# Loading an adjacency matrix in pieces of 2048 columns instead of 1024

## The edit

The ring has four pieces of 2048 columns in the same memory. One transfer takes one row tile by 2048 columns, and a piece is 8 transfers with one semaphore. TensorE waits for a whole piece before the first of its 8 units, and GpSimd waits until all 8 units are transposed before it loads the piece again. The last piece of the last block is loaded in two halves of 1024 columns, 4 transfers each, with a semaphore of its own for each half. In GpSimd's program the loads of a piece stand together.

```diff
-        slot_in = [sem(f"slot_in{i}") for i in range(SUPERS)]
+        slot_in = [sem(f"slot_in{i}") for i in range(SUPERS // 2)]
+        last_in = [sem(f"last_in{i}") for i in range(2)]
...
+        WIDES, WCOLS = SUPERS // 2, 2 * SCOLS
+
+        def pieces_of(w):
+
+            return edges[:, 2 * w:2 * w + 2].rearrange("p s g c n -> p (s g c n)").rearrange("p (k n) -> p k n", k=TILES)
...
-            def load(b, v, pairs_of=range(GTILES)):
-                for g in pairs_of:
-                    pool.dma_start(edges[:, v, g], adj_rows[:, b, g * PAIR:(g + 1) * PAIR, v * SCOLS:(v + 1) * SCOLS]
-                                   ).then_inc(slot_in[v], 16)
-
-            def loads(b, supers):
-                for v in supers:
-                    pool.wait_ge(turn_done, (b - 1) * UNITS + (v + 1) * SUB)
-                    load(b, v)
+            def load(b, w, tiles=range(TILES)):
+
+                for k in tiles:
+                    pool.dma_start(pieces_of(w)[:, k], adj_rows[:, b, k, w * WCOLS:(w + 1) * WCOLS]
+                                   ).then_inc(slot_in[w], 16)
+
+            def load_last(v):
+
+                h = v % 2 * SCOLS
+                for g in range(GTILES):
+                    pool.dma_start(pieces_of(WIDES - 1)[:, g * PAIR:(g + 1) * PAIR, h:h + SCOLS],
+                                   adj_rows[:, NB - 1, g * PAIR:(g + 1) * PAIR, v * SCOLS:(v + 1) * SCOLS]
+                                   ).then_inc(last_in[v % 2], 16)
+
+            def loads(b, wides):
+                for w in wides:
+                    if b == NB - 1 and w == WIDES - 1:
+                        for v in (2 * w, 2 * w + 1):
+                            pool.wait_ge(turn_done, (b - 1) * UNITS + (w + 1) * 2 * SUB)
+                            load_last(v)
+                    else:
+                        pool.wait_ge(turn_done, (b - 1) * UNITS + (w + 1) * 2 * SUB)
+                        load(b, w)
...
             pool_part(6)
-            loads(1, (0,))
             pool_rest(6)
             pool_part(7)
-            loads(1, (1,))
+            loads(1, (0,))
             pool_rest(7)
-            loads(1, range(2, SUPERS))
+            loads(1, range(1, WIDES))
...
                 combine(b - 2)
-                loads(b, (1, 2))
+                loads(b, (1,))
                 if b == H_BLOCK + 1:
                     add_chunks()
                 else:
                     attend(b - 2)
-                loads(b, range(3, SUPERS))
+                loads(b, range(2, WIDES))
...
-                    if w == 0:
-                        pe.wait_ge(slot_in[v], (b + 1) * 16 * GTILES)
+                    if b == NB - 1 and v // 2 == WIDES - 1:
+                        if w == 0:
+                            pe.wait_ge(last_in[v % 2], 16 * GTILES)
+                    elif w == 0 and v % 2 == 0:
+                        pe.wait_ge(slot_in[v // 2], (b + 1) * 16 * TILES)
```

More of the change, by code:

```diff
@@ L541, in _ @@
             load(0, 0)
-            load(0, 1)
             pool.memset(ident[:], 0.0).then_inc(ident_zero, 1)
@@ L551, in _ @@
             prods(1)
-            load(0, 2)
+            load(0, 1, range(GTILES))
             prods(2)
             prods(3)
-            load(0, 3)
+            load(0, 1, range(GTILES, TILES))
             prods_s(0)
             prods_s(1)
-            load(0, 4)
+            load(0, 2, range(GTILES))
             prods_s(2)
             prods_s(3)
-            load(0, 5)
+            load(0, 2, range(GTILES, TILES))
             pool.wait_ge(one_ready, 2)
@@ L565, in _ @@
             pool_rest(2)
-            load(0, 6)
+            load(0, 3, range(GTILES))
             pool_part(4)
-            load(0, 7)
+            load(0, 3, range(GTILES, TILES))
             pool_rest(4)
             pool_part(6)
-            loads(1, (0,))
             pool_rest(6)
             pool_part(7)
-            loads(1, (1,))
+            loads(1, (0,))
             pool_rest(7)
-            loads(1, range(2, SUPERS))
+            loads(1, range(1, WIDES))
             pool.wait_ge(coef_ready, 4)
@@ L694, in turn @@
                     ins = pe.transpose(turned[:, u % TURN_RING, k * P:(k + 1) * P],
-                                       edges[:, v, k // PAIR, k % PAIR, :].bitcast(BF16)[:, w:w + SUB * (P - 1) + 1:SUB],
+                                       pieces_of(v // 2)[:, k, v % 2 * SCOLS:(v % 2 + 1) * SCOLS].bitcast(BF16)[
+                                           :, w:w + SUB * (P - 1) + 1:SUB],
                                        ident_b[:])
```

## What the kernel has to compute

```python
def _L0_gnn_ref(h, adj, a):
    D = h.shape[1]                       # 64; h is 8192 x 64
    wh1 = h @ a[:D, :]
    wh2 = h @ a[D:, :]
    e = wh1 + wh2.T
    e = jnp.where(e > 0, e, 0.2 * e)
    scores = jnp.where(adj > 0, e, -9000000000000000.0)
    attention = jax.nn.softmax(scores, axis=1)
    return jax.nn.relu(attention @ h)

h = jnp.maximum(_layernorm(x, axis=-1), 0.0)
x = x + _L0_gnn_ref(h, adj, L0_gnn_a)
```

## Baseline

| | before |
|---|---|
| device time, median of 3 (lowest to highest), us | 694.0 (693.07 to 694.2) |
| device time of the profiled execution, us | 692.76 |
| its span, us | 691.0 |
| PE (TensorE matmul) busy, us | 607.5 (88%) |
| ACT (ScalarE) busy, us | 576.5 (83%) |
| DVE (VectorE) busy, us | 555.6 (80%) |
| POOL (GpSimd) busy, us | 327.7 (47%) |
| DMA, written | 75.00 MB, mean 109 GB/s |
| HBM read | 272.70 MB, 398 GB/s over the span |
| mean granted TensorE clock, share of full | 0.992 |

### Its profile

One profiled execution on the slowest core, in us unless ns is written; L12 is line 12 of the kernel. 1 busy time (PEld: TensorE's weight loads), 2 busy tenths in 40 slices (PEclk: granted clock), 3 DMA queues, 4 the chain that ended last, 5 costly groups with the idle time before them and its releaser, 6 DMA issues.

```text
span 691.0 us, 23354 instructions
## 1 busy us (share of the span) xinstructions
PE 607.5 (88%) x10437; PEld 602.8 (87%) x10437; DVE 555.6 (80%) x900; ACT 576.5 (83%) x585; POOL 327.7 (47%) x363
## 2 busy tenths in 40 slices
PE   0107999999999999999999999999989998999893
PEld 0007999999999999999999999999989898898893
DVE  6696999888886988888887888788867776777776
ACT  5107899999996999799997999799969987799850
POOL 3988995349832935375226533464227423411000
PEclk9999999999999999999999999999999999999997
DMA  9999999999999999999999999999999999999930
GB/s 176 105 116 107 107 107 107 107 107 107 107 108 107 115 121 107 128 107 107 126 110 107 107 107 128 107 107 108 128 107 107 107 109 126 107 107 107 128 32 17
DMA packets 73270, 75.00 MB, mean 109 GB/s; under 512 B 4432, under 2 KB 70096, under 8 KB 73168
## 3 DMA queue, kind: packets, MB, share of 16 engines
q0 software_dynamic: 69632, 67.13, 103.3%
q1 hardware_dynamic: 3536, 6.36, 2.8%
HBM read 272.70 MB, written 2.10 MB: 398 GB/s over the span
## 4 chain that ended last, share of the span: by engine, by line
PE 82%; DVE 6%; ACT 4%; issue 3%; POOL 2%; DMA 2%; SPq 0%; DVEq 0%; ACTq 0%
PE acc L707 64%; PE turned L694 16%; ACT work L647 3%; DMA h<-in_x 2%; PE acc L758 1%; POOL last L531 1%; DVE s_raw L807 1%; DVE work L886 1%; DVE seen L890 1%; POOL edges L451 0%; DVE quo L816 0%; DVE last L946 0%; DVE neg_t L822 0%; ACT val L622 0%; DVE quo L817 0%
## 5 line engine op out<-in xcount | busy, mean ns | idle before, releaser
L647 ACT ACTIVATE work<-s_row,t 128x1024 int8<-128x1024 f32 x512 | 540.1, 1163 | 15.4 <-DVE work L886 11.6
L707 PE MATMUL acc<-val,work 128*128 128x130 f16 x8192 | 518.0, 220 | 0.0
L707 PEld LDWEIGHTS acc<-val,work 128*128 128x128 fp8e5 x8192 | 484.9, 97 | 0.0
L451 POOL DMA_DIRECT2D edges<-in_adj x256 | 184.3, 723 | 247.0 <-PE turned L694 193.1
L885 DVE TENSOR_TENSOR work<-turned,work 128x512 int32<-128x512 int32 x256 | 176.5, 689 | 109.4 <-PE turned L694 109.1
L694 PE MATMUL turned<-ident_b,edges 128*128 128x128 bf16 x2048 | 162.9, 220 | 42.6 <-DMA edges<-in_adj 19.9
L890 DVE TENSOR_TENSOR seen<-turned,seen 128x512 int32<-128x512 int32 x256 | 175.0, 684 | 0.0
L886 DVE SCALAR_TENSOR_TENSOR work<-work,turned 128x512 int32<-128x512 int32 x256 | 173.3, 677 | 0.0
L694 PEld LDWEIGHTS turned<-ident_b,edges 128*128 128x128 bf16 x2048 | 132.2, 114 | 46.1 <-issue 23.7
L667 ACT ACTIVATE last<-acc 128x390 f32<-128x390 f32 (+1 forms) x42 | 15.5, 477 | 22.1 <-PE acc L707 22.1
L463 POOL TENSOR_TENSOR last<-last,coef 128x2080 f32<-128x2080 f32 x7 | 25.8, 3687 | 4.5 <-ACT last L667 4.3
(11 more groups left out here) (103 smaller groups left out, 187.1 us busy)
## 6 DMA issues: line engine op xcount, KB each, us to landing
edges<-in_adj POOLq DMA_DIRECT2D x256, 256.0 KB, 42.4
h<-in_x SPq DMA_DIRECT2D x4, 512.0 KB, 6.4
last<-in_x SPq DMA_DIRECT2D x8, 256.0 KB, 8.5
out<-last SPq DMA_DIRECT2D x8, 256.0 KB, 6.1
a_b<-in_L_gnn_a SPq DMA_DIRECT2D x1, 64.0 KB, 12.7
```

Of the source, the lines that this page charges most:

```text
L451: pool.dma_start(edges[:, v, g], adj_rows[:, b, g * PAIR:(g + 1) * PAIR, v * SCOLS:(v + 1) * SCOLS]).then_inc(slot_in[v], 16)
L647: ins = act.activation(side[:, :, c], s_row[:, b * ROWS:(b + 1) * ROWS], ACT.Sign, bias=t[:, chunk:chunk + 1], scale=1.0)
L707: ins = pe.matmul(acc[:, bank, o:o + 2 * W], mask[:, k * P:(k + 1) * P, c], (val1, val2)[m][:, u * PAIR + c, :], start=u == 0 and c == 0 a ...
```

## Expected

The prediction took the matrix transfers to bound the kernel. It summed 694.0 - 4 (larger packets) + 7.9 (tail) + 1.5 (empty queue) to about 699 us, with 690 to 706 in 8 cases of 10.

## On the chip

New time over old: 1.0118, so slower.

| | before | after |
|---|---|---|
| device time, median, us | 693.8 | 702.11 (701.32 to 702.54) |
| ratio, 95% interval | | 1.0118 [1.0103, 1.0133] |
| span of the profiled execution, us | 691.0 | 700.7 |
| packets of the load queue | 69632 | 37888 |
| one load issued on GpSimd, mean ns | 723 | 567 |

What follows compares the result with a forecast made beforehand.

Steps and rivals of the forecast that it cites:

- The tail: At the kernel's end: the last unit follows the last byte by about 17 us instead of 9.2, 7.9 us more.
- VectorE's stall: Combining on GpSimd moves behind 8 units instead of 4 and may stall VectorE, hidden while the transfers bound; no us given.
- Larger packets: In the matrix transfers, 627 us in all: halving the packets of almost all saves 0 to 10 us, 4 as a guess.
- The empty queue: At the first reload, moved behind more of GpSimd's work: the load queue may be empty for some us, 1.5 in the sum.

## Looking back

### Why the prediction was right in its direction and in what it missed

The main cause of the 8.3 us is not one thing but two limits of nearly equal height, either of which alone keeps the kernel at about 702 us. First, TensorE may begin the last whole piece of 2048 columns only when all of it has landed, at 645.6 us, and has 16 units of 2.29 us left from there. Second, VectorE's waits for GpSimd make TensorE late, so that it comes to that piece at 646.8 us. With GpSimd's sums (`combine`) moved ahead of the block's first load, and nothing else changed, the kernel took 703.9 us; with the last two pieces loaded in halves of 1024 columns, and nothing else changed, 702.3 us; with both edits 699.9 us, and 696.4 us when the halves covered the last two blocks.

*The tail.* The prediction said that the coarse piece would cost 7.9 us at the end, since TensorE must still do 16 units from the landing of the last whole piece, and that halving the last piece alone doesn't avoid it. That holds: with the sums moved ahead TensorE began that piece at 646.69 us, at its landing, after a wait of 2.18 us. The size was a little high. The last half landed 21.0 us after the piece, not 19.6, so the tail measured 6.5 us, and TensorE's low clock after the wait added 1.5 us in that run.

*VectorE's stall.* The prediction named it, put it at nothing and called it "hidden while the transfers bound". As a term of the sum that was nearly right: with the stall taken away alone the time did not fall, and TensorE came to the last whole piece only 1.2 us after its landing. But that was luck, since the prediction sized neither the stall nor the room for it. TensorE's lag against the kernel before grew by 10.3 us in the first block with the stall and by 6.9 us in the next; 12.5 us of this are two idle stretches (8.23 and 4.25 us) and the rest the granted clock, 0.50 after each of them. With the start's 5.7 us and 1 us in each of three more blocks the lag came to 26.0 us. The 18 us that the kernel before later spends waiting for its transfers (the lag fell from 26.0 to 7.8 us there) were all the room there was. The stall used up all of it, and so became a second limit behind which a finer tail wins nothing. A wait moved from 4 units to 8 in one engine's program moves everything that stands behind it there.

*Larger packets.* 0 to 10 us, 4 as a guess. While the transfers bind, two slots of 1024 columns were begun 9.94 us apart in the kernel before (635.13 and 645.07 us), so 19.88 us for 2048 columns; with the sums moved ahead a piece took 19.66 us (463.98 to 483.64). Over 32 pieces that is 7.0 us, 1.1%. The Trainium skill, "DMA: Bandwidth & Descriptors", section "Why small descriptors are slow (HBM only)", gives a fixed overhead of about 3 cycles per packet beside beats of 32 bytes; an estimate from that page, for reads of 4096 and 8192 bytes, is 131/128 against 259/256, or 1.2%. The trace agrees in size with its 1.1%; what a packet's cost is made of no run here shows.

*The empty queue.* 1.5 us in the sum; this is the term that was most wrong. The trace shows 7.5 us without transfers, because the first reload needs 8 transposed units (about 91 us) and stands behind more of GpSimd's work (95.1 us), while the ring ran dry at about 89.5 us. This eats the 7.0 us of the larger packets: the last byte landed at 667.8 us, against 666.5 before. With that reload in halves, on top of the sums moved ahead and the last two pieces in halves, the time fell from 699.9 to 695.9 us; alone it was not tried.

In sum the prediction had the transfers ending 2.5 us earlier and 7.9 us of tail; measured were 1.3 us later and 6.5 us. About 1.9 us more of the 9.7 between the profiled spans lie behind the issue of the last store, where the drain that closes GpSimd's program took 5.30 us instead of 2.69; the prediction had no term for it, and why it grew stays open. The 699 us were 3 us short of 702.1, and the range held it.

### What to carry to other kernels

When the grain of a ring is doubled, list what stands behind each wait for a slot in the program of the engine that issues the loads: here sums that another engine needed at a fixed point were held back, and moving them ahead of the wait was needed before a finer tail could help. A ring of larger pieces leaves the consumer a whole piece behind the last byte, and halving only the very last one doesn't cure it, because the consumer wins back only the difference between transfer and work on each piece, 1.4 us here. Two limits that coincide hide each other: either edit alone seemed useless or harmful, and only the two together, with the halves over two blocks, won 5.7 us on the changed kernel, 3.7 of them before the last store.

### What the runs showed of the hardware

- With larger packets in one queue, transfers of another landed later. The loads of `x` share the DMA engines with the first pieces of the matrix. With the larger packets VectorE began the last quarter of `h` at 18.7 us instead of 13.9, and its waits for `h` summed to 9.6 us instead of 4.7. The first unit came 4 to 5 us later, in every kernel of this study with these packets. The Trainium skill, "DMA: Bandwidth & Descriptors", section "Queues, rings and completion order", says that each DMA engine goes round the queues packet by packet; this fits, but the change also shortened the issue of these loads, and no run here separates the two.
- A short wait can cost TensorE its clock. In the kernel with GpSimd's sums moved ahead a wait of 2.18 us before the last whole piece was followed by matmuls at half speed (32 in 3.18 us instead of 2.01, the granted clock 0.57 from 646 to 650 us: part of that time at the lower level, 1.2 GHz); an equal wait at 504 us in the same kernel, and the wait of 2.37 us at the end of the kernel before, were followed by none.
- A load that GpSimd issues costs 567 ns with 128 rows of 2048 columns and 723 ns with 256 rows of 1024, for the same bytes.
- The drain that closes GpSimd's program took 2.69 us in the three kernels that loaded the last two blocks by 1024 columns, and 5.30 to 5.95 us in the other five. Why isn't shown.
